# Reordering the end of the attention: where two output products and one pair of layernorm statistics stand

**Profile.** How to read it: one execution, slowest core, us unless ns; L and a number is a source line. 1 busy time by engine, 2 the same in 40 slices (tenths; PEclk the granted TensorE clock), 3 DMA queues, 4 the chain that set the end, 5 groups by cost and what they waited for, 6 DMA issues and landing times. The chain is left out here.

```text
span 2197.5 us, 46933 instructions
## 1 busy us (share of the span) xinstructions
PE 2138.6 (97%) x13589; PEld 1920.2 (87%) x13589; DVE 1606.4 (73%) x4579; ACT 1271.5 (58%) x2775; POOL 832.2 (38%) x1028
## 2 busy tenths in 40 slices
PE   8999999999999999999999999999999999889986
PEld 6899999988888899898898888888889998779985
DVE  5777777778777777777777777777787777665545
ACT  4555555655655556556555555656555565546644
POOL 5333333343333533343234533433335433054443
PEclk9999999999999999999999999999999999999998
DMA  3100100100000120100000201000001100234467
GB/s 114 49 19 19 38 20 15 39 20 21 20 20 16 35 65 20 34 20 16 19 21 20 74 20 39 21 21 20 16 20 45 35 5 1 79 105 123 122 126 158
DMA packets 99632, 93.02 MB, mean 42 GB/s; under 512 B 7657, under 2 KB 94969, under 8 KB 99289
## 3 DMA queue, kind: packets, MB, share of 16 engines
q1 hardware_dynamic: 84488, 64.28, 10.0%
q0 software_dynamic: 14928, 26.16, 4.7%
HBM read 66.34 MB, written 25.12 MB: 42 GB/s over the span
## 5 line engine op out<-in xcount | busy, mean ns | idle before, releaser
L1132 POOL TENSOR_SCALAR probs<-probs,inverse 128x128 f32<-128x128 f32 (+7 forms) x512 | 381.3, 747 | 768.5 <-DVE inverse L1050 767.9
L959 ACT ACTIVATE probs<-banks,shift 128x128 f32<-128x128 f32 (+7 forms) x512 | 379.3, 741 | 248.4 <-DVE shift L1044 244.5
L965 ACT ACTIVATE probsT_high<-turnP 128x512 fp32r<-128x512 f32 (+2 forms) x640 | 323.0, 532 | 182.9 <-PE turnP L886 178.2
L1054 DVE TENSOR_TENSOR probsT_low<-turnP,probsT_high 128x512 fp32r<-128x512 f32 (+2 forms) x640 | 375.0, 603 | 22.9 <-ACT probsT_high L965 20.2
L886 PE MATMUL turnP<-ident,probs 128*128 128x128 f32 x2304 | 339.5, 272 | 0.2 <-issue 0.2
L1041 DVE TENSOR_REDUCE row_max<-banks 128x1 f32<-128x128 f32 (+6 forms) x448 | 307.2, 686 | 0.2
L886 PEld LDWEIGHTS turnP<-ident,probs 128*128 128x128 f32 x2304 | 275.8, 140 | 30.5 <-issue 0.4
L803 PE MATMUL unitP<-probsT_high,v_low 128*128 128x512 f32 (+2 forms) x640 | 253.6, 396 | 4.0 <-DVE probsT_low L1054 3.2
L876 PE MATMUL banks<-kT_high,qT_high 128*128 128x512 f32 (+2 forms) x768 | 235.6, 361 | 7.6 <-issue 3.3
L803 PE MATMUL unitP<-probsT_high,v_high 128*128 128x512 f32 (+2 forms) x640 | 230.2, 360 | 0.0
L803 PE MATMUL unitP<-probsT_low,v_high 128*128 128x512 f32 (+2 forms) x640 | 230.1, 360 | 0.0
(11 more groups left out here) (275 smaller groups left out, 5174.9 us busy)
## 6 DMA issues: line engine op xcount, KB each, us to landing
x_stage<-x_disp SPq DMA_DIRECT2D x71, 129.0 KB
raw_wqk<-in_L_attn_w_q SPq DMA_DIRECT2D x64, 128.0 KB, 2.2
raw_wqk<-in_L_attn_w_k SPq DMA_DIRECT2D x64, 128.0 KB, 2.3
raw_wv<-in_L_attn_w_v SPq DMA_DIRECT2D x32, 256.0 KB, 2.7
raw_wo<-in_L_attn_w_o SPq DMA_DIRECT2D x32, 256.0 KB, 2.7
stream<-y_rows POOLq DMA_DIRECT2D x16, 512.0 KB, 6.9
x_stage<-in_L_attn_query SPq DMA_DIRECT2D x8, 512.0 KB, 4.5
stream<-in_L_attn_query SPq DMA_DIRECT2D x4, 1024.0 KB, 6.0
```

The source lines that it names most:

```text
L959: act.activation(probs[quad][:, i, 0:keys], slot[:, at0:at0 + keys], ACT.Exp, bias=shift[:, row:row + 1], scale=SCALE, accum_out=row_sum[: ...
L965: act.activation(high, source, ACT.Copy).then_inc(turn_high, 1)
L1054: dve.tensor_tensor(low, source, high.bitcast(F32), ALU.subtract).then_inc(turn_low_done, 1)
L1132: pool.tensor_scalar(r, r, inverse[:, row:row + 1], 1.0, ALU.mult, ALU.mult).then_inc(divided, 1)
```

**Old kernel.**

- time, median of 3 runs: 2203.15 us (2200.56 to 2203.41)
- the profiled execution's own time: 2199.28 us
- its span in the profile: 2197.5 us
- TensorE matmul busy: 2138.6 us, 97% of the span
- VectorE busy: 1606.4 us, 73%
- ScalarE busy: 1271.5 us, 58%
- GpSimd busy: 832.2 us, 38%
- granted TensorE clock, mean of the span: 0.992

**Task.**

```python
q, k, v = (query @ w + b).reshape(B, T, 16, 128)            # for each of w_q, w_k, w_v
logits = einsum('bthd,bThd->bhtT', q, k) * 128 ** -0.5
logits = logits - 1e10 * (1 - causal_mask)
attn = einsum('bhtT,bThd->bthd', softmax(logits), v)
out = attn.reshape(B, T, 2048) @ w_o + b_o
x = layernorm(query + out)
shared = (silu(x @ Ws_gate) * (x @ Ws_up)) @ Ws_down
routed = sum over the 2 best experts of prob * ((silu(x @ We_gate[e]) * (x @ We_up[e])) @ We_down[e])
x = layernorm(x + shared + routed)
```

**Modification.** TAIL begins with the three turns of the last unit, then the first output product, then the rest of the unit; the second product comes behind the unit, ahead of the third and fourth. The statistics of the fourth product leave TAIL and are VectorE's first work in the next Block. `left` is the unit's list of turns and pv, `outs` the four products. A step's place in TAIL also orders the other engines' work on it.

```diff
-    TAIL = outs[:1] + left[:3] + outs[1:2] + left[3:] + outs[2:]
+    TAIL = left[:3] + outs[:1] + left[3:] + outs[1:]
     assert [s["kind"] for s in left[:4]] == ["turn"] * 3 + ["pv"]
     TAIL = [dict(s, place=k) for k, s in enumerate(TAIL)]
-    TAIL += [dict(kind="stats", k=s["j"], place=s["place"] + 2.25) for s in TAIL if s["kind"] == "o"]
+    TAIL += [dict(kind="stats", k=s["j"], place=s["place"] + 2.25) for s in TAIL if s["kind"] == "o" and s["j"] < 3]
...
+                rt.add_stats(dve, LAST, 3)
                 rt.add_moments(dve, LAST)
                 hidden_out(0, 0)
```

**Effect.** About level: a run takes 0.25% less time than it did.

| | before | after |
|---|---|---|
| time, median of 20 runs each | 2202.79 us (2200.56 to 2205.41) | 2196.49 us (2194.57 to 2201.34) |
| ratio of the times | | 0.9975, 95% interval 0.9968 to 0.9981 |
| the profiled execution's own time | 2199.28 us | 2196.61 us |
| its span in the profile | 2197.5 us | 2194.8 us |

The ratio means 0.0025 x 2202.8 = 5.5 us less, with an interval of 4.2 to 7.0 us.

What follows compares the result with a forecast made beforehand. The prediction took TensorE to bound this stretch: 2.0 + 0.75 = 2.8 us of waits, mostly reaching the end, plus at most half of 1.5 us from the clock, gave 2200.0 us, 8 in 10 between 2196.8 and 2202.8.

Steps and rivals of the forecast that it cites:

- sum of waits: At the end of the attention: the gate starts 2.0 + 0.75 = 2.8 us earlier, most of it reaching the end.
- The first wait: TensorE before the first output product: 1.89 us, only about 0.5 us shorter; first pv starts 2.0 us earlier.
- The moved product: The second output product covers about 1.5 of TensorE's 1.65 us wait; the third product stays 2.0 us earlier.
- The last statistics behind the opening: Without them the Block closes 0.75 us sooner behind VectorE; the later moments have slack.
- Most of the gain was to reach the end: Everything behind starts with the next Block, so most of the 2.8 us should reach the kernel's end.
- GpSimd, the expert weights or late moments: If these set the routed part's start and delay the first hidden product, the time ends near 2204 us.
- the clock's term: Behind the Block's opening: with about 1.2 us idle the clock may hold, giving up to 1.5 us; half counted at most.
- the likeliest case: Whole kernel: time within 0.2% of before, chance 0.71.
- the case that was given 1 in 4: Whole kernel: faster by over 0.2%, chance 0.25.

**Why the prediction was right in its sum of waits and too small in the clock.**

The main cause of the 5.5 us (4.2 to 7.0) has two parts, and both were measured: 2.82 us of TensorE's waits taken out at the end of the attention, and 1.54 us because the shorter idle time at the opening of the next Block no longer halves TensorE's clock. Together they are 4.36 us, inside the interval.

- **The first wait was foretold to shrink by 0.5 us only, because the turns (the transposes of the probabilities) need GpSimd's last division.** So it was: TensorE's wait fell from 1.89 to 1.34 us, and it now ends with GpSimd. That a second output product no longer stands ahead of the first pv (probabilities times values) makes the rest: the pv starts 4.14 us after TensorE fell idle behind the last matmuls ahead of this list (1870.74 - 1866.60), where it was 6.15 us (1868.99 - 1862.84). That is 2.01 us, with 2.0 foretold. (The foretold start of 1866.95 is 1866.94 by its own terms, which changes nothing.)
- **The moved product was to cover 1.5 us of the wait for the last head.** That wait fell from 1.65 to 0.22 us, and the third product, which needs that head, kept its lead: 14.63 us from the same place before, 12.61 us after.
- **The last statistics behind the opening were to bring 0.75 us, with slack for the moments (the layernorm's means and spreads).** Alone they moved the opening of the next Block, counted from that place, by 0.77 us (19.73 to 18.96), the reordering alone by 2.00 us (to 17.73), both by 2.82 us (to 16.91). The moments end later behind the opening, but VectorE's first product for the MLP's hidden values still waits 1.59 us for TensorE.
- **Most of the gain was to reach the end; GpSimd, the expert weights or late moments might have eaten it.** Nothing ate it: from the first matmul of the router's ranking (rankB) to the end two traces of the kernel before took 278.6 and 278.1 us, two of the changed kernel 278.0 and 277.3 us. From the place where TensorE fell idle to the end it was 334.7 and 333.8 us, and now 328.2 and 328.8 us.
- **The step that missed is the size of the clock's term.** The prediction saw the clock at a mean of 0.67 behind the opening and said that up to 1.5 us might come back, but counted half of it at most. (The 0.67 over 3.50 us that it went by is 3.50 x 0.33 = 1.2 us; the halved stretch runs on for another 1.1 us behind the end of that row.) The whole comes back: in four traces with 1.99 us of idle time at the opening (the kernel before twice, the reordering alone, and the kernel before with a later wait filled) the clock was halved for 3.41 us right behind it, and 7.21 or 7.22 us passed to the first matmul into yP (the MLP's down product, after 24 matmuls of gate and up); in four traces with 1.12 to 1.20 us (the changed kernel twice, the statistics alone, and the kernel before with eight idle transposes put into that time) it stayed at full speed, and 5.67 or 5.68 us passed. The last of these has the old order and the old statistics, so it is the idle time and not the reordering that decides. In its trace another halved stretch ended 16 us ahead of the opening, and that is not what spared it: with the later wait filled, one ended 3.2 us ahead of the opening, and the clock was halved behind the opening all the same.
- So the likeliest case was put within 0.2%, at 3.15 us less, and the kernel became 0.25% faster (0.19 to 0.32), the case that was given 1 in 4. By the ratio the time is 0.9975 x 2203.15 = 2197.6 us, near the lower end of the stated 2196.8 to 2202.8; the median of the runs themselves, 2196.49 us, is 0.3 us below it.

About 1.1 us of the 5.5 is not assigned. Other halved stretches come and go: one 16 to 18 us behind the opening, worth 1.3 to 1.5 us, was in both traces of the kernel before and in one of two of the changed kernel; one fell once behind the wait of 1.89 us and once behind that of 1.66 us, which the change shortens or removes. The granted clock of every run allows an estimate of all of them together: its mean is 0.99060 in 42 runs of the kernel before, taken beside the experiments, and 0.99185 in the 20 of the changed kernel, which is 20.7 and 17.9 us of full clock not granted, 2.8 us less, give or take 1.4 by the spread of the runs. So the clock may have given back the 1.1 us too, beyond the 1.54 of the opening; as the interval reaches down to 1.4 us, that is not shown.

The Trainium skill, page "TensorE: Matmul & The Clock Gate", section "What's actually happening", has the clock at either 1.2 or 2.4 GHz, set by how busy the engine has lately been; the traces agree, with 0.50 in the halved stretches and 0.99 or 1.00 in those beside them. The same page's section "Terms" puts the penalty at the halved time times a half, an estimate of 3.41 x 0.5 = 1.7 us for one stretch; the traces show 1.54 us at the opening.

**What to carry to other kernels.**

A short wait of the engine that bounds the kernel costs its own length and, where the clock is halved behind it, close to half of such a stretch again: here 0.8 us less idle time at a Block's opening was worth another 1.54 us. So when a wait is shortened, read the granted clock of the microseconds behind it, up to the end of the halved stretch. Where a second trace has the stretch at the same place, its full price belongs in the sum, weighed by the chance that it goes; whether it goes with a shorter wait can be tested by filling the wait, as the eight idle transposes did here. A wait is filled with work that doesn't depend on it (turns ahead of a product that needs a head, a product ahead of two that need the next), and what the next Block can do as well is kept out of the list that closes the last one.

**What the runs showed of the hardware that was not expected.**

- Between the kernel's start and its last 11 us, halved clock came in stretches of 3.41 us or twice that, and idle times of 0.8 to 2.0 us were enough to stand ahead of one. The idle time's length alone does not tell from one place to another: 1.99 us at the opening was followed by one in 4 of 4 traces (1.12 to 1.20 us there in 0 of 4), 1.89 or 1.90 us behind the unit before in 1 of 5, 1.65 or 1.66 us ahead of the third product in 1 of 5, and the 0.83 to 1.14 us that follow the small router products (16 columns each) in 5 of 7. What sets these apart was not tried.
- Two such stretches in the middle of the attention, near 618 and 1089 us, move everything behind them by some 1.5 us each: the first trace of the kernel before has neither, that of the changed kernel both, and the two lie 3.76 us apart at the end of the attention, though the code up to there is the same. Two traces must be laid over each other at the place of the change and not at their start.
- A halved stretch near 2116 us, in the first trace of the kernel before and not in that of the changed one, cost nothing at the end: without it TensorE waits 5.40 instead of 3.97 us, near 2139 us, for an add of VectorE, which stands behind statistics that wait for a DMA (4.86 instead of 3.44 us).
